# Score staging buffers, band-matrix building moved to VectorE, and added matmul bursts in a local-attention plus mixture-of-experts kernel

## The diff under test

Five things are done. The tanh gets output buffers `tanb` of its own, where it wrote over `argb`. `t_ub` builds the band on VectorE alone: it clears `uwide` and adds 16 shifted, scaled identity matrices into it, with a drain before each; before, VectorE made 16 scaled identities (`Dall`) and TensorE added them up by 16 matmuls with a shifted identity. The 128 halo columns of the second projection go to the bank `ptf` and no longer to the other projection bank. After the scores of each span TensorE runs 20 matmuls on data that nothing reads (`warm_burst`), and 48 such before the first window. The constant `iw` is no longer loaded.

```diff
         idf = en(nc.sbuf_tensor("idf", [128, 128], F32))
-        iwb = en(nc.sbuf_tensor("iwb", [128, 448], BF16))
         idb = en(nc.sbuf_tensor("idb", [128, 128], BF16))
...
                       inc="dc", inc_amt=16)
-        P.add("gpsimd", lambda e: e.dma_start(out=iwb[:], in_=d_iw),
-              inc="dgc", inc_amt=16)
         P.add("gpsimd", lambda e: e.dma_start(out=idb[:], in_=d_id),
...
             argb = [aen(nc.sbuf_tensor(f"argb{i}", [128, GW * 512], BF16)) for i in range(2)]
-            tanb = argb
-            Dall = aen(nc.sbuf_tensor("Dall", [128, KW * 128], BF16))
+            tanb = [aen(nc.sbuf_tensor(f"tanb{i}", [128, GW * 512], BF16)) for i in range(2)]
             scf = aen(nc.sbuf_tensor("scf", [16, 512], F32))
...
             ptw = aen(nc.psum_tensor("ptw", [128, 1024], BF16))
-            ptf = aen(nc.psum_tensor("ptf", [128, 448], F32))
+            ptf = aen(nc.psum_tensor("ptf", [128, 192], F32))
             pB = [aen(nc.psum_tensor(f"pB{i}", [128, 512], F32)) for i in range(2)]
...
             ev_s_bbuf = None
-            ev_upsum_free = None
-            ev_dall_free = None
             zscr_free = [None]
...
                             last = e.matmul(
-                                pq[1 - bk][:, 0:128],
+                                ptf[:, 64:192],
                                 w2s[:, k * H + c * 128: k * H + (c + 1) * 128],
                                 xnw[:, k * 768 + 640: k * 768 + 768],
                                 start=(k == 0), stop=(k == HC - 1))
                         return last
                     evm = P.add("tensor", pmm,
                                 waits=[ev_w2, ev_win, ev_qp_bankfree[bk],
-                                       ev_qp_bankfree[1 - bk]], inc="t")
+                                       ev_ptf_tail, ev_sctv], inc="t")
                     win_readers.append(evm)
                     P.add("vector", lambda e, c=c, bk=bk: e.tensor_copy(
                         pjw[:, c * 768 + 128: c * 768 + 640], pq[bk][:, 0:512]),
                         waits=[evm])
-                    ev_pj = P.add("vector", lambda e, c=c, bk=bk: e.tensor_copy(
-                        pjw[:, c * 768 + 640: c * 768 + 768],
-                        pq[1 - bk][:, 0:128]), inc="v")
+                    ev_pj = P.add("vector", lambda e, c=c: e.tensor_copy(
+                        pjw[:, c * 768 + 640: c * 768 + 768], ptf[:, 64:192]),
+                        inc="v")
                     ev_qp_bankfree[bk] = ev_pj
-                    ev_qp_bankfree[1 - bk] = ev_pj
+                    ev_ptf_tail = ev_pj
                     pp()
...
                                 qw[:, c * 512:(c + 1) * 512], op=A.add),
-                                waits=[ev_q_sp, ev_pj_sp, argb_free[i],
-                                       tanb_free[i]],
+                                waits=[ev_q_sp, ev_pj_sp, argb_free[i]],
                                 inc="v" if ci == GW - 1 else None)
...
                     scf[:], psc[0:16, 0:512]), waits=[ev_sc], inc="v")
-                ev_sc_prev = ev_scev
+                ev_sc_prev = warm_burst(20, waits=[ev_scev])
                 ev_sct = None
...
                     def f():
-                        nonlocal ev_upsum_free, ev_dall_free
-
-                        def dbuild(e, blk=blk):
+                        def ub(e, blk=blk, ui=ui):
+                            e.memset(uwide[ui][:], 0.0)
                             last = None
                             for k in range(KW):
+                                off = k + 121
                                 wcol = wts[:, blk * KW + k: blk * KW + k + 1]
-                                last = e.tensor_scalar(
-                                    Dall[:, k * 128:(k + 1) * 128], idb[:],
-                                    wcol, None, op0=A.mult)
+                                e.drain()
+                                last = e.scalar_tensor_tensor(
+                                    uwide[ui][:, off: off + 128], idb[:], wcol,
+                                    uwide[ui][:, off: off + 128],
+                                    op0=A.mult, op1=A.add)
                             return last
-                        evd = P.add("vector", dbuild,
-                                    waits=[ev_wt, ev_idb, ev_dall_free], inc="v")
+                        state[f"ub{blk}"] = P.add(
+                            "vector", ub, waits=[ev_wt, ev_idb, uw_free[ui]],
+                            inc="v")
                         P.drain("vector")
-
-                        def umm(e):
-                            last = None
-                            for k in range(KW):
-                                s0_ = 39 - k
-                                last = e.matmul(
-                                    ptf[:, 64:448],
-                                    Dall[:, k * 128:(k + 1) * 128],
-                                    iwb[:, s0_: s0_ + 384],
-                                    start=(k == 0), stop=(k == KW - 1))
-                            return last
-                        evm = P.add("tensor", umm,
-                                    waits=[evd, ev_iw, ev_upsum_free, ev_sctv],
-                                    inc="t")
-                        ev_dall_free = evm
-                        ev = P.add("vector", lambda e, ui=ui: e.tensor_copy(
-                            uwide[ui][:], ptf[:, 64:448]),
-                            waits=[evm, uw_free[ui]], inc="v")
-                        ev_upsum_free = ev
-                        state[f"ub{blk}"] = ev
                     return f
...
                 return iter(thunks)
+
+            def warm_burst(n, waits=()):
+                def wb(e, n=n):
+                    last = None
+                    for _ in range(n):
+                        last = e.matmul(psc[:, 0:512], idb[:], argb[0][:, 0:512],
+                                        start=True, stop=True)
+                    return last
+                return P.add("tensor", wb, waits=list(waits), inc="t")
+
+            P.add("vector", lambda e: e.memset(argb[0][:], 0.0))
+            P.drain("vector")
+            ev_warm0 = P.add("vector", lambda e: e.memset(argb[1][:], 0.0), inc="v")
+            ev_sc_prev = warm_burst(48, waits=[ev_idb, ev_warm0])
 
```

## The computation

```python
# x: (8, 2048, 1024); one batch element per core; K = 16, pl, pr = 7, 8
def attn(inputs, w1, w2, v):
    x_pad = jnp.pad(inputs, ((0, 0), (pl, pr), (0, 0)))
    idx = jnp.arange(T)[:, None] + jnp.arange(K)[None, :]
    proj = x_pad @ w2
    local_proj = proj[:, idx]
    q = inputs @ w1
    score = jnp.squeeze(jnp.tanh(local_proj + q[:, :, None, :]) @ v, -1)
    weight = jax.nn.softmax(score, axis=-1)
    return jnp.einsum('btk,btkh->bth', weight, x_pad[:, idx])

x = x + layernorm(attn(layernorm(x), w1, w2, v))
x = x + layernorm(moe_top2_of_8_plus_shared(layernorm(x), ...))
```

## Baseline

| what | value |
| --- | --- |
| time, median of 3 runs | 3377.87 us (3373.92 to 3377.96) |
| the profiled execution's own time | 3376.76 us |
| its span on the slowest core | 3375.1 us |
| spans of the eight cores | 3355.1 to 3375.1 us |
| busy TensorE / VectorE / ScalarE | 2634.9 / 1169.5 / 536.3 us |
| granted TensorE clock, 127 to 243 us (a score stage) | 0.57 |
| first tanh of spans 0, 1, 2 | 116.04, 302.53, 508.67 us |

### Its profile

The page is one execution under the profiler, slowest core; times in us unless marked ns, Lnnn a source line. Parts: engine busy times, 40 slices in busy tenths (PEclk is TensorE's granted clock), DMA queues, the critical chain, the costliest instruction groups (busy, mean ns, idle before and its releaser), DMA issues.

```text
span 3375.1 us, 32157 instructions; the slowest of 8 cores (3355.1 to 3375.1 us)
## 1 busy us (share of the span) xinstructions
PE 2634.9 (78%) x11754; PEld 1154.0 (34%) x11754; DVE 1169.5 (35%) x2428; ACT 536.3 (16%) x474; POOL 505.4 (15%) x551
## 2 busy tenths in 40 slices
PE   2665564655224999999999999679999999999994
PEld 1222131211012444444444444334444444444442
DVE  4444544444534222222222222442222222222225
ACT  2432505225021010010010011010110010010010
POOL 0000000000000222222222222112221122222220
PEclk9767585675656999999999999889999999999996
DMA  7000000000202687768778779457696686777772
GB/s 159 1 0 1 0 0 0 0 0 0 19 0 23 62 82 70 72 65 78 67 66 80 68 67 91 66 69 69 62 88 63 64 87 64 70 74 74 74 68 63
DMA packets 626201, 179.56 MB, mean 53 GB/s; under 512 B 618624, under 2 KB 619904, under 8 KB 626048
## 3 DMA queue, kind: packets, MB, share of 16 engines
q0 software_dynamic: 621488, 160.66, 50.4%
q1 hardware_dynamic: 4560, 16.84, 1.4%
HBM read 329.71 MB, written 8.39 MB: 100 GB/s over the span
## 4 chain that ended last, share of the span: by engine, by line
PE 73%; DVE 14%; ACT 6%; issue 3%; DMA 1%; DVEq 1%; ACTq 0%; another core or an unknown queue 0%; SPq 0%; POOLq 0%
PE py L922 21%; PE pg L857 11%; PE pu L872 11%; PE py L872 9%; PE py L857 9%; ACT argb L400 4%; PE psc L409 3%; DVE argb L393 3%; PE ptf L487 2%; PE pq L325 2%; PE pq L344 1%; DVE Dall L475 1%; DMA x<-x 1%; DVEq L62 1%; PE pg L954 1%
## 5 line engine op out<-in xcount | busy, mean ns | idle before, releaser
L922 PE MATMUL py<-hpr,wdb 128*128 128x512 bf16 x3168 | 717.4, 390 | 46.3 <-DVE hpr L894 40.1
L922 PEld LDWEIGHTS py<-hpr,wdb 128*128 128x128 bf16 x3168 | 314.8, 100 | 442.8 <-issue 93.8
L857 PE MATMUL pg<-xm_fm,wgb 128*128 128x512 bf16 x1728 | 393.9, 381 | 3.0 <-DVE cwb L817 3.0
L843 POOL DMA_DIRECT2D wgb<-wg x176 | 155.5, 883 | 1577.9 <-DVE x L600 897.2
L872 PE MATMUL pu<-xm_fm,wub 128*128 128x512 bf16 x1728 | 390.6, 379 | 0.0
L409 PE MATMUL psc<-argb,vspb 128*16 128x512 bf16 x512 | 228.7, 598 | 202.6 <-ACT argb L400 202.6
L940 DVE SCALAR_TENSOR_TENSOR yfm<-py,yfm 128x1024 f32<-128x1024 f32 x128 | 156.8, 1225 | 505.8 <-PE py L922 498.8
L882 ACT ACTIVATE sgb<-pg 128x1024 bf16<-128x1024 f32 x108 | 110.6, 1024 | 1355.9 <-PE pg L857 1355.9
L857 PE MATMUL py<-xm_fm,wgb 128*128 128x512 bf16 x1440 | 325.5, 379 | 0.0
L872 PE MATMUL py<-xm_fm,wub 128*128 128x512 bf16 x1440 | 325.5, 379 | 0.0
L886 DVE TENSOR_TENSOR t1b<-sgb,pu 128x1024 bf16<-128x1024 bf16 x108 | 131.9, 1221 | 548.0 <-PE pu L872 548.0
(11 more groups left out here) (110 smaller groups left out, 1270.6 us busy)
## 6 DMA issues: line engine op xcount, KB each, us to landing
wgb<-wg POOLq DMA_DIRECT2D x176, 256.0 KB, 4.8
wub<-wu POOLq DMA_DIRECT2D x176, 256.0 KB, 4.7
wdb<-wd POOLq DMA_DIRECT2D x128, 352.0 KB, 6.7
x<-x SPq DMA_DIRECT2D x4, 2048.0 KB, 25.8
out<-osc SPq DMA_DIRECT2D x16, 512.0 KB, 2.6
wgb<-wgs POOLq DMA_DIRECT2D x22, 256.0 KB, 5.2
wub<-wus POOLq DMA_DIRECT2D x22, 256.0 KB, 4.7
wdb<-wds POOLq DMA_DIRECT2D x16, 352.0 KB, 6.8
```

The lines of the kernel that those rows point to most:

```text
L843: evlg_ = P.add("gpsimd", lambda e, sl=sl, src_g=src_g: e.dma_start(out=wgb[sl][:], in_=src_g.rearrange("(c p) j -> p c j", p=128)), waits ...
L857: last = e.matmul(gb[:, gg * 512:(gg + 1) * 512], wgb[sl][:, c * 128:(c + 1) * 128], xm_fm[:, c * T + tof + gg * 512: c * T + tof + (gg + ...
L922: last = e.matmul(pbank[pyn][:, gg * 512:(gg + 1) * 512], wdb[sl][:, ic * 128:(ic + 1) * 128], hpr[:, ic * TH + gg * 512: ic * TH + (gg + ...
```

## A guess before measuring

In the attention half no engine was taken to be full; hand-overs between in-order engines set the time. Scores -83, band -80, bursts +27 and +6 summed to -130 us, giving 3248 us, range 3205 to 3295.

## On the chip

Change in run time: -2.0%.

The changed kernel takes 3308.91 us (median of 9 runs) against 3375.41 us before: a ratio of 0.9802, 95% interval 0.9791 to 0.9812, or 66.5 us less. The forecast was 3248 us, 130 us less. Times given as two to four single values are those of the executions that no slower state of a die disturbed.

A forecast was written before the change was run, and what follows sets the result against it.

The forecast's parts named there:

- Scores: Score stages of the attention half: separate tanh outputs take a group from 2.8 to 2.0 us, 104 groups, saving 83 us.
- Band: Band building on VectorE alone: 6 us saved in each of twelve interleaved blocks, 2 us in the last four, 80 us.
- The step itself: One of 16 dependent steps in VectorE's new band chain: 0.28 us plus a 0.08 us gap.
- Bursts: Unused TensorE matmuls: 80 ahead of the score transposes add about 27 us, the first 48 add 6 us.
- The halo bank: Separate bank for the second projection's halo columns: gives nothing, because the next projection still waits for the same copy.

## Looking back

### Why the prediction was wrong

The direction was right and the size wrong: 130 us were forecast and 66.5 us came. The cause of the gain is the tanh's own output buffers. With them alone, the old band builder kept and no bursts added, the kernel took 3280.3 us, 95 us less than before. The bursts give 28 us of that back: the changed kernel without them took 3279.5 and 3281.3 us against 3308.9. The new band builder, with the new halo bank, adds nothing to either side: with the old ones put back beside buffers and bursts the kernel took 3305.0 and 3308.3 us.

**Scores: -83 forecast, -93 measured.** The mechanism was right: the loop through one buffer (add, tanh, matmuls, 5.61 us for two groups) was cut. It was taken to end at 2.0 us a group, tanh plus matmuls at their old pitch. It ended at 1.80 us, ScalarE back to back, because TensorE's four matmuls shrank too, from 1.87 us to 1.02 us: the granted clock in the first score stage went from 0.52 (the 1.2 GHz level) to 0.98 (near 2.4 GHz), and it was as high without bursts. The first span gained 29.6 us and the others 21 us each, where 26 and 19 us were forecast.

**Band: -80 forecast, nothing measured. This is the step that failed.** There are 16 blocks of 128 tokens; the band work of twelve is interleaved with the next span's projections and scores, that of the last four stands alone. The prediction credited 6 us in each of the twelve and 2 us in each of the four. The 6 us come from TensorE's side: 5.25 us of waiting and 4.7 us of matmuls a block go, and some 4 us of waiting under the new chain were to stay, with one projection run beneath it. But both engines run in order, and the block's path went through VectorE: scale, wait for TensorE, copy, 8.2 us a block. The new builder holds VectorE 7.4 us, so about 0.8 us a block was to be had. TensorE had no projection left to put beneath the chain; it had run ahead while VectorE did the statistics of the block before, and its freed time turned into waiting, 7.2 us a block. That the chain is on the path was shown by halving it: 8 steps fewer in each of 16 blocks took 57 us off the three stretches between the score stages and the tail behind the last, 0.44 us a step.

**The step itself was mis-sized** as well: 0.36 us was taken, from a 128-column cast plus a small gap; it measured 0.42 us, 353 ns of work and a gap of some 70 ns. Over 256 steps that is 16 us. The Trainium skill, in "VectorE: DVE Perf Modes", section "The TRN2 errata", says that VectorE and ScalarE pay a fixed extra cost for each instruction with a source in SBUF, so that many small tiles pay it many times. The trace fits this but does not single it out, as the operations differ: one step on 128 columns takes 353 ns, an addition of 512 bf16 columns of two tensors 420 ns.

**The small remainder was eaten by the clock.** Before, a block's 16 band matmuls stood right behind TensorE's wait and took the low clock (granted 0.50 to 0.66 over them in each of the 16 blocks), and the 8 projection matmuls behind them took 1.89 us. With the band matmuls gone, the projection is what stands behind the wait: after 8.92 us idle, TensorE ran the next 8 projection matmuls at 0.50, in 3.62 us instead of 1.89, and the granted clock of the whole stretch between two score stages fell from 0.84 to 0.74. The prediction had no term for this. With 40 unused matmuls a block under the chain the same 8 took 1.89 us and the three stretches between the score stages fell from 272.3 to 261.3 us in all. That is 13.4 us under the 274.7 of before, beside an estimated 10 us for VectorE's shorter hold (12 x 0.8). The Trainium skill, in "TensorE: Matmul & The Clock Gate", section "HAM oscillation", says that TensorE falls back to half rate when waits keep breaking up its work, and begins each next stretch slowly. The trace agrees, 3.62 against 1.89 us. With 24 unused matmuls, which left TensorE idle for 3.73 us before the needed ones, the 8 still took 3.62 us.

**Bursts: +33 forecast, +28 measured** against the kernel without them. The total is near by luck, as its two parts were off in opposite ways. For those ahead of the softmax 27 us were forecast at a pitch between the two clocks; they ran at the high one, 4.4 us for 20, 18 us in all. For the 48 in front 6 us were forecast; they pushed the first window back by 10 us.

**The halo bank** was taken to give nothing, because TensorE still waits for the copy of the second projection. That wait stays: 22.8 us before, 30.0 us after, summed over the attention half. What the bank is worth by itself no run shows; together with the builder it is worth nothing that shows.

What stays open: in the profiled executions the changed kernel is 70.0 us ahead at the start of the expert half, and in the measured times 66.5 us at the end. The expert half differs between cores by up to 20 us, and this remainder was not pursued.

### What to carry to other kernels

When work is moved from one in-order engine to another, price the move by how long each engine is held from the first instruction of the exchange to the last, waits included, and not by the busy time that goes away: the block's path ran through VectorE both before and after. Ask also what will stand first behind a wait: here the matmuls that were taken away had run at TensorE's low clock, and the needed ones then ran at it in their place. Giving the tanh of a three-engine loop its own output buffers was worth all of the gain here. Unused matmuls cost their full length here where they stood ahead of needed ones (4.4 us for 20). Put into the idle time, they kept the clock when 0.29 us of it was left at the end, and did not when 3.73 us was left.

### What the runs showed of the hardware that was not expected

TensorE's granted clock rose in the score stage although its busy share there did not. A score stage runs from the first to the last tanh of a span. Parts of the first, before (core 2) and after (core 6); a row gives start and end, length, busy time and count of TensorE's matmuls and weight loads, VectorE, ScalarE and GpSimd, then the granted clock, DMA share and GB/s:

```profile
127.00:204.00 77.00, 49.72 (x110) 10.44 (x110) 38.73 (x109) 53.37 (x28) 0.00 (x0) 0.52 0.00 0
```

```profile
127.00:181.00 54.00, 31.61 (x121) 9.00 (x120) 41.55 (x116) 53.69 (x30) 0.00 (x0) 0.98 0.00 1
```

TensorE was busy for 65% of the time before and 59% after, but in less time it ran more matmuls: 110 in 77 us before, 121 in 54 us after. (The 0.57 in the table of before is for 127 to 243 us, which takes in some 39 us behind this score stage.) Timelines of TensorE there, before and then after:

```profile
147.93 1.87 PE L409 MATMUL psc<-argb,vspb 128*16 128x512 bf16 x4 [0.72 <-ACT argb L400]
...
150.94 1.87 PE L409 MATMUL psc<-argb,vspb 128*16 128x512 bf16 x4 [1.15 <-ACT argb L400]
```

```profile
149.17 1.02 PE L402 MATMUL psc<-tanb,vspb 128*16 128x512 bf16 x4 [0.78 <-ACT tanb L393]
...
150.97 1.02 PE L402 MATMUL psc<-tanb,vspb 128*16 128x512 bf16 x4 [0.78 <-ACT tanb L393]
```

The waits between groups are about as long (0.72 and 1.15 us against 0.78 us), yet the clock stays at its high level in the one and not in the other. What TensorE did ahead of the stage is not the difference. With the buffers alone and no bursts it came into the stage as before the change, after 6.08 us idle, and its first 8 matmuls took 3.67 us (3.66 before); there the granted clock was 1.00 from 125 to 131 us, while before the change it was 0.76 from 127 to 133 us and 0.50 from 133 to 140 us. Which property of the work decides was not tried.
